# Attention and experts on one core: where VectorE makes its key additions, two normalisations and a reciprocal within a step

## The chip, the cores and the metric

The kernel runs on one core of a Trainium2 chip. The metric is the device time in microseconds, over several runs of the same program. Engines: TensorE (PE, with its weight loads as PEld), VectorE (DVE), ScalarE (ACT), GpSimd (POOL), SyncE (SP, which here only issues transfers). Each has its own queue and they meet in semaphores.

## The reference, cut to what matters

```
xn = layernorm(x)                                   # x: 8 batches, 1024 tokens, 256 wide
h  = layernorm(xn) * ln_scale + ln_bias
c_q, c_kv = h @ w_down_q.T, h @ w_down_kv.T         # 128 wide
q, k, v = up-projections, 16 heads of 64; q, k turned (rope)
attn = softmax(q @ k.T / 8)                         # 1024 x 1024 per head and batch
s = (attn @ v) @ w_out.T + xn
g = silu(ffn(xn))                                   # router, 8 experts, 2 a token, capacity 2561
return x + s * g
```

The change lies wholly in the attention. There a pair of heads is handled at a time, 8 pairs in 8 batches, 64 pairs.

## The kernel before, in words

Every engine has its program written out by hand, with semaphores. The attention loop has a body for each pair i (`body`, called by `run`), of eight steps g = 0..7. Work of four pairs runs in it side by side: scores, exponentials and values of pair i; the maxima and the low parts of pair i+1; the projections and rotations of pairs i+2 and i+3; denominators, reciprocals and output of pairs i-1 and i-2.

The softmax needs a maximum per query ahead of its exponentials, and it needs it over all keys of the row. It is taken from a second run of the product of query and keys, on 512 key pairs: TensorE writes the difference of two keys' scores into a PSUM bank `fr[h]` (`differ`, L1346), ScalarE takes its Relu in place (L1185), TensorE adds the second key's score (`add`, L1349), and VectorE reduces the bank to one column (`maximum`, L1019). There is one bank for each of the two heads of the pair, and one slot of 128 queries for each head per step.

In a step TensorE runs, in this order:
1. `step_x`: the differences of head 0 for this step's slot into `fr[0]` (waits for the last head 0 maximum, `s_tr[0]`), and the addition of head 1 for the slot before. Then VectorE can take the head 1 maximum of that slot.
2. the scores of units 2g and 2g+1 (L1326); a unit is 128 keys by 512 queries, both heads.
3. `step_y`: the addition of head 0 (waits for ScalarE, `s_pos[0]`), and the differences of head 1 into `fr[1]`. It waits for the head 1 maximum (`s_tr[1]`). Then VectorE can take the head 0 maximum.
4. a side job: in steps 1, 3, 5, 7 a projection (L1385), in 2 and 6 a transpose of the maxima (L1379), in 4 the denominators (L1395).
5. the values of two units of the step before (L1339).

ScalarE makes an exponential tile `ex[k]` for each unit (L1161). VectorE adds the eight tiles of each half of the queries into two accumulators (`add_keys`, L1032, 128x1024): keys 0 to 3 into one, 4 to 7 into the other, six additions a half, twelve a pair. The first of an accumulator adds two tiles; each of the others reads what the one before it wrote, and waits for it (`s_sum`). In an even step two additions fall due, in an odd step one. `exps` waits for the addition that read the tile it overwrites; POOL, behind the sixth addition of a half, adds the two accumulators with an accumulating transfer (L914), and the denominators wait for that.

The denominators go: matmul in step 4 of the next pair, a copy by ScalarE (`den_copy`, L1195), four transfers issued by SP that spread them over the partitions (L852), the reciprocal on VectorE (`recip`, L1043), a write to DRAM (L857) and four broadcast transfers back (L861). The pair after that, VectorE multiplies the copied output with it (`normalise`, L1050, once a half), and SP stores the result (L865). On SP's queue these stand behind the loads of a body: spread, store, broadcast.

VectorE's order within a step before the change: the head 1 maximum, the parts of step 0, 1, 3, 5 or 7 that make `kdif`, the key steps, the rotation products or a low part, all but the last of the due additions, the head 0 maximum, the last of the due additions, then a low part or a rotation product in steps 1, 3 and 5. The first normalisation stands at the end of step 4, the reciprocal and the second normalisation at the end of step 7.

Of the kernel before, what the change touches and what calls it, by code (L numbers as in the profile page):

```python
# [36 lines left out]
KT = S // P  # L37
# [15 lines left out]
class At:  # L53
# [13 lines left out]
    def next(self, d):  # L67
        return At(self.base, self.off + d)


def wait(eng, sem, value):
    if not (isinstance(value, int) and value <= 0):
        eng.wait_ge(sem, value)
# [644 lines left out]
def attend_parts(nc, ctx, below, bridge, io, scr, keep, pj, rt):  # L718


    with ExitStack() as tiles:
# [3 lines left out]
        UNITS = NH2 * KT  # L725
# [62 lines left out]
        def rotated(e, j, x):  # L788

            if isinstance(j.n(), int) and j.n() == 0:  # L790
                e.wait_ge(s_prod[x], 3)
            else:
                e.wait_ge(s_rot[x], j.n(32))

        def slot_of(i, g):

            return (i, g + 6) if g < 2 else (i.next(1), g - 2)
# [174 lines left out]
        def vector(e, ex_vector):  # L972
            def turn_cos(j, x):
                e.wait_ge(s_raw[x], j.n(2, 2))
                wait(e, s_hi[x], j.n())
                if x == Q:
                    wait(e, s_lo, j.n(2, -1))
                else:
                    wait(e, s_fold, j.n(1))
                    wait(e, s_step, j.n(2))  # L980
                    wait(e, s_far, j.n(1))
                e.tensor_tensor(out=rot[x][:, :], in0=raw[x][:, :], in1=cos[:, :], op=ALU.mult).then_inc(s_prod[x], 1)

            def turn_sin(j, x):

                rotated(e, j.next(-1), x)
                e.tensor_tensor(out=swp[x][:, :], in0=raw[x][:, :], in1=sin[:, :], op=ALU.mult).then_inc(s_prod[x], 1)  # L987
# [9 lines left out]
            def low(j, x):  # L997
                e.wait_ge(s_hi[x], j.n(1, 1))
                src = step if x == K else rot[Q]
                e.tensor_tensor(out=lo[x][j.u][:, :], in0=src[:, :], in1=hi[x][j.u][:, :].bitcast(F32), op=ALU.subtract).then_inc(s_lo, 1)  # L1000

            def fold(j):
                rotated(e, j, K)
                e.tensor_tensor(out=kdif[j.u][:, :], in0=rot[K][:, bank[0]], in1=rot[K][:, bank[1]], op=ALU.subtract).then_inc(s_fold, 1)

            def key_steps(j):

                rotated(e, j, K)
                wait(e, s_hi[K], j.n())
                wait(e, s_lo, j.n(2))  # L1010
                e.tensor_copy(step[:, 0:2 * P], rot[K][:, 0:2 * P]).then_inc(s_step, 1)
                e.tensor_tensor(out=step[:, 2 * P:], in0=rot[K][:, 2 * P:], in1=rot[K][:, 0:S - 2 * P], op=ALU.subtract).then_inc(s_step, 1)

            def maximum(j, k, h, ready):

                if k % QB == 0 and h == 0:
                    wait(e, s_tf, j.n(2, k // QB - 1))
                e.wait_ge(ready, j.n(NSLOT_Q, k + 2 - (h == 0)))
                e.reduce_max(mx[k // QB][:, h * QB + k % QB:h * QB + k % QB + 1], fr[h][:, :], AX.X).then_inc(s_tr[h], 1)  # L1019

            def add_keys(i, n, k):

                a, first = k // (KT // 2), k % (KT // 2) == 1
                e.wait_ge(s_exp, i.n(UNITS, KT * n + k + 1))
                acc = sums[n][a][i.u][:, :, :]
                if not first:
                    e.wait_ge(s_sum, i.n(2 * NADD, NADD * n + ADDED[k] - 1))
                elif a == 0:
                    wait(e, s_df, i.n(1, n - 1))
                else:  # L1030
                    wait(e, s_one[n], i.n(16))
                e.tensor_tensor(out=acc, in0=ex[k - 1][:, :, :] if first else acc, in1=ex[k][:, :, :], op=ALU.add).then_inc(s_sum, 1)  # L1032

            def additions(i, prev, g):

                j, u = (i, 2 * g - 2) if g else (prev, UNITS - 2)
                due = [(j, u // KT, m) for m in (u % KT, u % KT + 1) if j and m % (KT // 2)]
                return (due[:-1], due[-1:])

            def recip(i, halves=slice(0, 2), k=0):  # L1040
                e.wait_ge(s_denc, i.n(64, 32 * halves.stop))
                wait(e, s_recd, i.n(32))
                e.reciprocal(recc[:, :, halves, :], denc[:, :, halves, :]).then_inc(s_recc, 1)  # L1043

            def normalise(i, n):
                e.wait_ge(s_rec[n], i.n(32, 32))
                e.wait_ge(s_osb, i.n(2, n + 1))
                if n == 0:
                    e.wait_ge(s_store[i.u], i.same(16, 16))
                e.tensor_tensor(out=oT[i.u][:, bank[n]], in0=osb[n][i.u][:, :], in1=rec[n][:, :], op=ALU.mult).then_inc(s_ot, 1)  # L1050
# [39 lines left out]
            def body(i, prev, ahead):  # L1090
                one, two = i.next(1), i.next(2)
                older = prev and not (isinstance(i.n(), int) and i.n() < 2)
                more, most = ahead >= 1, ahead >= 2
                for g in range(NG):
                    if g < 3 or more:
                        maximum(*(slot_of(i, g - 1) if g else (i, 5)), 1, s_x)
                    if g == 0 and more:
                        fold(one)
                    if g == 1 and more:
                        key_steps(one)  # L1100
                    if g == 3 and most:
                        turn_cos(two, Q)
                    if g == 5 and most:
                        turn_cos(two, K)
                    if g == 7 and more:
                        low(one, K)
                    early, late = additions(i, prev, g)
                    for added in early:
                        add_keys(*added)
                    if g < 2 or more:  # L1110
                        maximum(*slot_of(i, g), 0, s_y)
                    for added in late:
                        add_keys(*added)
                    if g == 1 and more:
                        low(one, Q)
                    if g == 3 and most:
                        turn_sin(two, Q)
                    if g == 4 and older:
                        normalise(prev.next(-1), 0)
                    if g == 5 and most:  # L1120
                        turn_sin(two, K)
                    if g == 7 and prev:
                        recip(prev)
                    if g == 7 and older:
                        normalise(prev.next(-1), 1)
                    if not ahead:
                        ex_vector["early"](e, g)
                    if not prev and g < 7:
                        next(choice, None)
                    if not prev and g == 7:  # L1130
                        for _ in choice:
                            pass
                        e.memset(ones[:, :], 1.0)

            def tail(i):
                for n, k in ((1, KT - 2), (1, KT - 1)):
                    add_keys(i, n, k)
                for n in range(NH2):
                    normalise(i.next(-1), n)
                recip(i, slice(0, 1))  # L1140

            run(e, prologue, body, tail)
            last = At(0, NPAIR - 1)

# [1170 lines left out]
```

## Time and profile before

| | |
|---|---|
| median of 3 runs | 3696.93 us (3694.65 to 3699.7) |
| the profiled execution | 3694.65 us, its span 3693.1 us |
| TensorE busy | 3626.7 us, 98% |
| VectorE busy | 3198.4 us, 87% |
| ScalarE busy | 2773.1 us, 75% |
| GpSimd busy | 1198.0 us, 32% |
| granted TensorE clock, mean | 0.997 of full speed |

Busy shares are of the span. The attention loop takes the larger part of it, some 2400 us; the experts and the output follow. Matmuls are pipelined, and their ends in a trace are modelled, so for TensorE the starts say more than the lengths.

### The profile page before, as it was taken

How to read it: one execution, taken by the hardware profiler on the slowest of the kernel's cores; microseconds unless marked ns; L12 is line 12 of the kernel's file. 1: busy time of each engine (PE TensorE's matmuls, PEld its weight loads, DVE VectorE, ACT ScalarE, POOL GpSimd, SP SyncE). 2: the span in 40 equal slices, each digit the busy share in tenths (PEclk: the TensorE clock that was granted, in tenths of full speed). 3: DMA queues.
4: the chain of work that ended last, by engine and by line, in shares of the span. 5: the costliest groups of instructions: out<-in, count | busy, mean ns of one | idle time of the engine just before them, and what ended most of it. 6: DMA issues, size and time to landing. Idle time of an engine off the chain costs nothing. (4 is left out here: it accounts for less than half of the span.)

```text
span 3693.1 us, 76388 instructions
## 1 busy us (share of the span) xinstructions
PE 3626.7 (98%) x23848; PEld 2352.4 (64%) x23848; DVE 3198.4 (87%) x4340; ACT 2773.1 (75%) x4016; POOL 1198.0 (32%) x1178
## 2 busy tenths in 40 slices
PE   6989999999999999999999999999999999999999
PEld 5754444444444444444444444444699999999998
DVE  8868999999999999999999989999777777777799
ACT  5767888888888888887888888888766666666665
POOL 2202222222222222222222222223366666666400
PEclk9999999999999999999999999999999999999999
DMA  7975666666666666666666666665566666666798
GB/s 261 358 262 136 175 167 173 170 168 171 163 174 160 181 160 181 155 183 157 180 160 174 166 173 170 166 170 147 169 218 224 219 214 216 224 214 216 234 370 274
DMA packets 378435, 724.72 MB, mean 196 GB/s; under 512 B 105277, under 2 KB 253886, under 8 KB 342272
## 3 DMA queue, kind: packets, MB, share of 16 engines
q0 software_dynamic: 83504, 340.66, 35.8%
q1 hardware_dynamic: 292816, 382.71, 31.3%
q10 hardware_dynamic: 2048, 0.53, 0.1%
q8 instruction: 34, 0.56, 0.1%
q14 instruction: 33, 0.27, 0.0%
HBM read 453.60 MB, written 138.81 MB: 160 GB/s over the span
## 5 line engine op out<-in xcount | busy, mean ns | idle before, releaser
L1161 ACT ACTIVATE at_ex<-at_st 128x1024 f32<-128x1024 f32 x1024 | 1049.7, 1026 | 114.6 <-PE at_st L1326 101.3
L1339 PE MATMUL at_pv<-at_ex,at_v 128*64 128x512 f32 x4096 | 991.6, 605 | 0.0
L1019 DVE TENSOR_REDUCE at_mx<-at_fr 128x1 f32<-128x512 f32 x1024 | 705.4, 689 | 238.1 <-PE at_fr L1349 195.6
L1185 ACT ACTIVATE at_fr<-at_fr 128x512 f32<-128x512 f32 x1024 | 602.7, 589 | 290.2 <-PE at_fr L1349 244.9
L1339 PEld LDWEIGHTS at_pv<-at_ex,at_v 128*64 128x64 f32 x4096 | 248.4, 136 | 478.4 <-issue 463.0
L1032 DVE TENSOR_TENSOR at_sum<-at_sum,at_ex 128x1024 f32<-128x1024 f32 x448 | 544.9, 1216 | 3.7 <-ACT at_ex L1161 2.4
L1349 PE MATMUL at_fr<-at_kfar,at_qh 64*128 64x512 f32 x1024 | 460.0, 449 | 5.5 <-DVE at_mx L1019 5.0
L1346 PE MATMUL at_fr<-at_kdif,at_qh 64*128 64x512 f32 x1024 | 460.3, 449 | 3.5 <-DVEq L674 2.5
L1346 PEld LDWEIGHTS at_fr<-at_kdif,at_qh 64*128 64x128 f32 x1024 | 188.1, 184 | 416.4 <-issue 362.7
L1861 PE MATMUL ex_o<-ex_w,ex_hT 128*128 128x256 f32 x3408 | 426.0, 285 | 0.9 <-DVE ex_out L1726 0.9
L1845 PE MATMUL ex_h<-ex_xT,ex_w 128*128 128x256 f32 x3408 | 421.1, 283 | 1.8 <-ACT ex_hs L1801 1.5
L1845 PEld LDWEIGHTS ex_h<-ex_xT,ex_w 128*128 128x128 f32 x3408 | 414.1, 192 | 3.0 <-issue 2.6
L1861 PEld LDWEIGHTS ex_o<-ex_w,ex_hT 128*128 128x128 f32 x3408 | 413.2, 192 | 1.1 <-DVE ex_out L1726 1.1
L1326 PE MATMUL at_st<-at_qh,at_kh 64*128 64x512 f32 x2048 | 407.4, 394 | 5.4 <-DMA at_top<-at_mneg 5.1
L1326 PE MATMUL at_st<-at_ql,at_kh 64*128 64x512 f32 x2048 | 402.7, 389 | 0.0
L1326 PE MATMUL at_st<-at_qh,at_kl 64*128 64x512 f32 x2048 | 402.6, 389 | 0.0
L920 POOL DMA_DIRECT2D at_rotq<-at_swpq x126 | 111.4, 1031 | 842.2 <-DVE at_swpq L987 841.5
L1779 ACT ACTIVATE ex_w<-seam_stage 128x1024 fp32r<-128x1024 f32 x142 | 142.6, 1051 | 286.1 <-PE ex_o L1861 286.1
L1651 POOL DMA_INDIRECT scr_eo<-ex_out,mid_slots x142 | 253.2, 1783 | 215.6 <-DVE ex_out L1726 179.6
L1032 DVE TENSOR_TENSOR at_sum<-at_ex 128x1024 f32<-128x1024 f32 x224 | 272.4, 1216 | 1.7 <-ACT at_ex L1161 1.7
L914 POOL DMA_DIRECT2D at_sum<-at_sum x95 | 88.5, 931 | 519.2 <-DVE at_sum L1032 495.1
L1326 PEld LDWEIGHTS at_st<-at_qh,at_kl 64*128 64x128 f32 x2048 | 193.1, 185 | 45.6
(208 smaller groups left out, 6119.7 us busy)
## 6 DMA issues: line engine op xcount, KB each, us to landing
at_cq<-scr_c SPq DMA_DIRECT2D x62, 1024.0 KB, 6.3
at_ck<-scr_c SPq DMA_DIRECT2D x62, 1024.0 KB, 5.1
at_sum<-at_sum POOLq DMA_DIRECT2D x95, 512.0 KB, 6.1
scr_v<-pj_v SPq DMA_DIRECT2D x64, 512.0 KB, 6.9
at_v<-scr_v SPq DMA_DIRECT2D x64, 512.0 KB, 6.6
mid_rec<-scr_rec SPq DMA_DIRECT2D x256, 128.0 KB, 3.0
scr_o<-mid_oT SPq DMA_DIRECT2D x64, 512.0 KB, 3.1
at_rotq<-at_swpq POOLq DMA_DIRECT2D x126, 256.0 KB, 4.8
```

Source lines behind the costliest of these rows:

```text
L1019: e.reduce_max(mx[k // QB][:, h * QB + k % QB:h * QB + k % QB + 1], fr[h][:, :], AX.X).then_inc(s_tr[h], 1)
L1032: e.tensor_tensor(out=acc, in0=ex[k - 1][:, :, :] if first else acc, in1=ex[k][:, :, :], op=ALU.add).then_inc(s_sum, 1)
L1161: e.activation(ex[k][:, :, :], st[u % 2][:, :, :], ACT.Exp, scale=SCALE).then_inc(s_exp, 1)
L1185: e.activation(fr[h][:, :], fr[h][:, :], ACT.Relu).then_inc(s_pos[h], 1)
L1326: mm = e.matmul(st[u % 2][:, h, :], kk[rows[h], :] if t == 3 else kk[rows[h], keys], qq[rows[h], bank[n]], start=(t == 0 and kt < 2), stop ...
L1339: mm = e.matmul(pv[n][rows[h], :], v[i.u][:, kt, rows[h]], ex[kt][:, h, :], start=(kt == 0), stop=(kt == KT - 1))
L1346: return e.matmul(fr[h][:, :], query_tile(j, k, h), kdif[j.u][rows[h], :], start=True, stop=True)
L1349: return e.matmul(fr[h][:, :], query_tile(j, k, h), kfar[j.u][rows[h], :], start=False, stop=True, skip_group_check=True)
L1651: e.indirect_dma_start(out=scr["eo"], out_offset=bass.IndirectOffsetOnAxis(ap=slots[:, g * GT + c:g * GT + c + 1], axis=0), in_=out[g % 2] ...
L1779: e.activation(w2_half(a.u, 0, k), half2(raw2[a.u], k), ACT.Copy).then_inc(s_w2h, 1)
L1845: mm = e.matmul(phid[:, j, f % 2 * GP:(f % 2 + 1) * GP], w1[q][:, ws, f, k, :], xT[q][:, xs, k, :], start=(ws + xs + k == 0), stop=(ws == ...
L1861: mm = e.matmul(po[:, c, 0:D], hT[q][:, hh, f, c * P:(c + 1) * P], w2[q][:, ws, f, :], start=(hh + ws + f == 0), stop=(hh == 1 and f == NF ...
```

## The change

It reorders instructions on VectorE within the body of the attention loop, and adds or removes none. All due additions now stand behind the head 0 maximum. The first normalisation moves from the end of step 4 to ahead of the head 0 maximum of step 2, the second from the end of step 7 to ahead of the head 0 maximum of step 6, the reciprocal from the end of step 7 to the end of step 6.

```diff
-            def additions(i, prev, g):
-
-                j, u = (i, 2 * g - 2) if g else (prev, UNITS - 2)
-                due = [(j, u // KT, m) for m in (u % KT, u % KT + 1) if j and m % (KT // 2)]
-                return (due[:-1], due[-1:])
+            def add_two(i, u):
+
+                n, k = u // KT, u % KT
+                for m in (k, k + 1):
+                    if m % (KT // 2):
+                        add_keys(i, n, m)
...
+                    if g == 2 and older:
+                        normalise(prev.next(-1), 0)
                     if g == 3 and most:
                         turn_cos(two, Q)
                     if g == 5 and most:
                         turn_cos(two, K)
+                    if g == 6 and older:
+                        normalise(prev.next(-1), 1)
                     if g == 7 and more:
                         low(one, K)
-                    early, late = additions(i, prev, g)
-                    for added in early:
-                        add_keys(*added)
                     if g < 2 or more:
                         maximum(*slot_of(i, g), 0, s_y)
-                    for added in late:
-                        add_keys(*added)
+                    if g:
+                        add_two(i, 2 * g - 2)
+                    elif prev:
+                        add_two(prev, UNITS - 2)
                     if g == 1 and more:
                         low(one, Q)
                     if g == 3 and most:
                         turn_sin(two, Q)
-                    if g == 4 and older:
-                        normalise(prev.next(-1), 0)
                     if g == 5 and most:
                         turn_sin(two, K)
-                    if g == 7 and prev:
+                    if g == 6 and prev:
                         recip(prev)
-                    if g == 7 and older:
-                        normalise(prev.next(-1), 1)
```

In the tail the last two additions are written with the new helper, in the same order as before.

## Rows read from the trace of the kernel before

**Rows 1.** Busy time of each engine, 500 to 2500 us of the span.
```profile
core 0: us, PE busy (x) PEld busy (x) DVE busy (x) ACT busy (x) POOL busy (x), PEclk, DMA share, GB/s
500.00:2500.00 2000.00, 1996.68 (x11881) 978.81 (x11879) 1810.55 (x2141) 1627.42 (x2353) 502.17 (x596) 1.00 0.66 169
```

**Rows 2.** Waits of the weight loads, 500 to 2500: total, times, longest, us.
```profile
PEld at_fr L1346 <- issue: 304.3, 375, 0.8
PEld at_fr L1346 <- DVE at_mx L1019: 43.0, 53, 0.8
```

**Rows 3.** VectorE over one pair, and one Relu: start, length in us, idle before.
```profile
1524.46 0.24 DVE L1043 RECIPROCAL mid_recc<-mid_denc 128x16 f32<-128x16 f32 x1
...
1528.13 0.69 DVE L1019 TENSOR_REDUCE at_mx<-at_fr 128x1 f32<-128x512 f32 x1
...
1528.73 1.22 DVE L1032 TENSOR_TENSOR at_sum<-at_sum,at_ex 128x1024 f32<-128x1024 f32 x1
...
1530.15 0.69 DVE L1019 TENSOR_REDUCE at_mx<-at_fr 128x1 f32<-128x512 f32 x1 [0.20 <-PE at_fr L1349]
...
1530.67 0.61 ACT L1185 ACTIVATE at_fr<-at_fr 128x512 f32<-128x512 f32 x1
...
1539.18 0.69 DVE L1019 TENSOR_REDUCE at_mx<-at_fr 128x1 f32<-128x512 f32 x1 [0.56 <-PE at_fr L1349]
...
1546.04 0.69 DVE L1019 TENSOR_REDUCE at_mx<-at_fr 128x1 f32<-128x512 f32 x1 [0.23 <-PE at_fr L1346]
...
1558.24 0.69 DVE L1019 TENSOR_REDUCE at_mx<-at_fr 128x1 f32<-128x512 f32 x1 [0.55 <-PE at_fr L1349]
...
1561.72 0.25 DVE L1043 RECIPROCAL mid_recc<-mid_denc 128x16 f32<-128x16 f32 x1
1561.88 0.63 DVE L1050 TENSOR_TENSOR mid_oT<-mid_osb,mid_rec 128x512 f32<-128x512 f32 x1
```

**Rows 4.** TensorE, same pair: step_y of even steps, first matmul behind the odd ones'.
```profile
1527.42 0.39 PE L1349 MATMUL at_fr<-at_kfar,at_qh 64*128 64x512 f32 x1
...
1531.76 0.97 PE L1385 MATMUL at_pv<-at_ck,at_wk 128*128 128x512 f32 x3
...
1536.24 0.39 PE L1349 MATMUL at_fr<-at_kfar,at_qh 64*128 64x512 f32 x1
...
1540.68 0.97 PE L1385 MATMUL at_pv<-at_ck,at_wk 128*128 128x512 f32 x3
...
1545.61 0.39 PE L1349 MATMUL at_fr<-at_kfar,at_qh 64*128 64x512 f32 x1
...
1550.83 0.97 PE L1385 MATMUL at_pv<-at_cq,at_wq 128*128 128x512 f32 x3
...
1555.31 0.39 PE L1349 MATMUL at_fr<-at_kfar,at_qh 64*128 64x512 f32 x1
...
1559.74 0.97 PE L1385 MATMUL at_pv<-at_cq,at_wq 128*128 128x512 f32 x3
```

**Rows 5.** VectorE's timeline in the last pair and behind it.
```profile
2615.66 2.54 DVE L1032 TENSOR_TENSOR at_sum_odd<-at_sum_odd,at_ex 128x1024 f32<-128x1024 f32 x2
2618.12 1.22 DVE L1032 TENSOR_TENSOR at_sum<-at_ex 128x1024 f32<-128x1024 f32 x1
...
2656.53 2.35 DVE L1683 TENSOR_TENSOR ex_w<-seam_stage,ex_w 128x1024 fp32r<-128x1024 f32 x2
```

**Rows 6.** A late maximum and the matmul behind the step_y that it releases.
```profile
2581.64 0.68 DVE L1019 TENSOR_REDUCE at_mx<-at_fr 128x1 f32<-128x512 f32 x1
...
2582.44 0.18 PEld L1349 LDWEIGHTS at_fr<-at_kfar,at_qh 64*128 64x128 f32 x1 [0.47 <-issue]
...
2582.91 0.27 PE L1379 MATMUL at_pv<-keep_ident,at_mx 128*8 128x128 f32 x1
```

**Rows 7.** SP's transfers of broadcast and spread, and the page's time to landing.
```profile
1529.71 2.53 SPq L861 DMA_DIRECT2D mid_rec<-scr_rec  x4
...
1548.07 3.81 SPq L852 DMA_DIRECT2D mid_denc<-mid_den  x4
...
mid_rec<-scr_rec SPq DMA_DIRECT2D x256, 128.0 KB, 3.0
```

More of the change, by code:

```diff
@@ L1135, in tail @@
             def tail(i):
-                for n, k in ((1, KT - 2), (1, KT - 1)):
-                    add_keys(i, n, k)
+                add_two(i, UNITS - 2)
                 for n in range(NH2):
```

## The prediction

> **What bounds the kernel now.** I read the stretch view first, for the middle of the attention part [rows 1]. Of 2000 us TensorE is busy 1996.68 at a granted clock of 1.00 (the full 2.4 GHz), VectorE 1810.55. So TensorE sets the pace, and whatever the change does to VectorE only counts where it makes TensorE wait or spares it a wait. Second, the view of waits [rows 2] says how much there is to be spared. VectorE's maximum (L1019) is named as the releaser of 53 weight loads with 43.0 us. But the same load has 304.3 us "<-issue", with the same longest of 0.8 us: that is the idle time of the load path while the last long values matmuls run, not a stall. Third, the timelines of VectorE [rows 3] and TensorE [rows 4] over one head pair, which is where the change acts. The reciprocal comes round after 1561.72 - 1524.46 = 37.26 us [rows 3]: that is the time of a pair, and all pairs from the third on have it until the last few.
>
> The order to keep in mind in each step g: TensorE does step_x (the sum for head 1's previous maximum and the differences for head 0), the scores, step_y, a side matmul, the values. step_y overwrites head 1's bank, so it waits until VectorE's head 1 maximum, the first thing VectorE does in the step, has read it. That is the gate. VectorE now sits idle ahead of that maximum in the odd steps: 0.20 us in step 1, 0.56 in step 3, 0.55 in step 7 [rows 3]. That idle is all the slack there is ahead of the gate in those steps, besides what the scores give.
>
> **The change part by part.**
> First part, the order of the additions. In the even steps two additions fall due. Now one stands ahead of the head 0 maximum, in time in which that maximum can't run anyway, because its bank isn't ready before step_y. After the change both stand behind it. No work is added, but 1.2 us moves from a place where VectorE has to wait for TensorE to a place behind which the next step's gate stands. In the odd steps only one addition is due, and it stood behind the maximum before, so nothing changes there.
>
> What the block behind step_y costs, from the start of step_y's matmul:
> - to the maximum of its result 0.43 us (1545.61 [rows 4] to 1546.04, released by it after 0.23 us of idle [rows 3]);
> - the maximum, start to next start, 0.60 us (1528.13 to 1528.73 [rows 3]);
> - two additions back to back, the second reading what the first wrote. All four pairs are of this kind (keys 2 and 3, or 6 and 7, of a half). Before, a maximum always lay between. The last pair shows them together: x2 in 2.54 us of 1.22 each, and the next instruction starts 2.46 us after the first [rows 5]. Two 128x1024 operations without such a link take 2.35 together instead of 2.54 [rows 5], so two additions would then need 2.46 - 0.19 = 2.27. I take 2.46, the row of this very instruction;
> - then the head 1 maximum of the odd step and the release of step_y. One late pair shows that gate closed: maximum at 2581.64, the weight load at 2582.44 after 0.47 us of idle, the matmul behind step_y at 2582.91 [rows 6]: 1.27 us from the maximum's start.
> Sum: 0.43 + 0.60 + 2.46 + 1.27 = 4.76 us from step_y of the even step to the first matmul behind step_y of the odd one. Against it stand today's intervals [rows 4]:
> - step 0 to 1: 1527.42 to 1531.76, 4.34 us; late by 0.42
> - step 2 to 3: 1536.24 to 1540.68, 4.44; late by 0.32
> - step 4 to 5: 1545.61 to 1550.83, 5.22; not late, 0.46 to spare
> - step 6 to 7: 1555.31 to 1559.74, 4.43; late by 0.33
>
> Second part, the moved reciprocal. It goes from step 7 to behind the additions of step 6, and there it is 0.16 us more ahead of the gate (1561.72 to 1561.88 [rows 3]): step 7 is late by 0.49. It needs the spread denominators. Their four transfers are issued from 1548.07 in 3.81 us [rows 7], so by 1551.9; small transfers land in some 3 us (the 128 KB ones, 3.0 us [rows 7]), so about 1555. The reciprocal would come at about 1555.31 + 0.43 + 0.60 + 2.46 = 1558.8. Some 4 us of cover: no wait. Behind it on VectorE would stand the maximum of step 7, and behind that TensorE, if that cover were gone.
>
> Third part, the two normalisations. They go ahead of the head 0 maximum of steps 2 and 6. There the first addition has left a hole of 1.22 us (the length in rows 3), and the normalisation that takes its place is 0.63 long (1561.88 [rows 3]). So the head 0 maximum isn't later than now, and they cost nothing; what they leave behind is room in steps 4 and 7, between which and TensorE stands no gate without slack. If that hole were smaller than I read it, up to 0.6 us would come ahead of the two additions, in steps 2 and 6. The first one needs the broadcast reciprocals of the pair before last. Now they are issued from 1529.71 (2.53 us for the four [rows 7]), that is 5.0 us behind the end of the reciprocal, and land by some 1535.3. With the reciprocal about 3 us earlier in its pair they are in by 1532.5, before step_y of step 2 at 1536.24, ahead of which the normalisation will run; and SP no longer has to sit out the second normalisation before it stores and broadcasts. On SP the store and broadcast stand ahead of the next pair's loads, so these can only come earlier. POOL's accumulating transfer of the sums waits for the sixth addition of a half, which ends about 1 us later; its result is wanted steps later. Cost nothing, and no gain either, for TensorE waits for none of them.
>
> Sum: 0.42 + 0.32 + 0.49 = 1.23 us a pair. Steps behind the odd ones recover nothing of it, as TensorE has no idle to give back [rows 1]. It counts for the pairs from the third to the last but one, 61: 75 us. Pairs 1 and 2 wait for other work and the last has no such gates. The profiled execution's own time is 3694.65 us (span 3693.1), so 3770; the median of the runs shown is 2.3 above it, which is 3772.
>
> The bounds. Low: the additions need only 2.27, and the release is as quick as that of ScalarE's Relu, the other gate of step_y: it ends at 1530.67 + 0.61 = 1531.28 [rows 3], and the matmul behind step_y starts 0.48 us later [rows 4], where it is 0.59 behind the maximum's end in rows 6. Then each of the three costs 0.19 + 0.11 = 0.30 less, 0.33 us a pair, 20 us, 3717 from the median. One of the two alone: 0.66 to 0.90 a pair, 40 to 55 us. High: as much again the other way, 0.90 us a pair more, 55 us, 3827; I hold that far end for less likely than the low one, since both rows taken are already the dearer of two.
>
> A rule speaks for a smaller price of the pair. By the Trainium skill, "VectorE: DVE Perf Modes", section "The DRAIN you can't avoid", an operation waits for the pipe to empty either way and a semaphore between two adds nothing; by that rule the linked pair would take the 2.27 of the unlinked one, and the time would be the 3737 of the second rival below. The trace has 2.54 beside 2.35, so I don't follow it.
>
> **The rivals.**
> (a) The forecast, slower by 60 to 95 us: 0.62.
> (b) Linked additions are as quick as unlinked ones where a PSUM read follows. Then 0.23 + 0.13 + 0.30 = 0.66 us a pair, 40 us, 3737. For it: the 2.35 us row. Against it: the 2.54 us row, which is this instruction. With all that ends between 3705 and 3757: 0.22.
> (c) More than 95 us, because VectorE's lateness runs on from step to step (the odd steps are full: in steps 3 and 5 a rotation product stands behind the addition) or the store of the output collides with the accumulating transfers: 3790 to 3810. Against it: even step 4 to 5 has 0.46 us to spare. 0.07.
> (d) Faster. The one mechanism: the head 0 maximum comes earlier by 0.28 us in step 0 (1528.13 against 1527.42 + 0.43), and if the 43.0 us of loads released by it [rows 2] were a true gate of step_x, TensorE would win up to 0.28 x 61 = 17 us, 3678. It decides if that gate is later than the one of step_y. Against it: that load's idle is at most the same 0.8 us whether it is put down to VectorE or to issue, so it is the values matmuls that make it. 0.04.
> (e) No change: the gate isn't on TensorE's path, since the late load of one bank is made good inside the following values matmuls. Then 3697. Against it: rows 6, where the matmul behind it came late too. 0.05.
>
> **How the numbers follow.** (a) is the likeliest, 3772. The range takes in most of (b) and of (c): 3722 to 3808. Within 0.2% (7.4 us, about what a measurement of this kernel can tell from no change): (e) and a shade of the low end, 0.05; faster 0.04; slower 0.91.
>
> **What would show it.** In the profile after: TensorE busy less, or its waits for L1019 up from next to nothing at step_y's load; the pair 38.5 us instead of 37.26; x2 of L1032 in 2.54 us behind the head 0 maximum of every even step; idle of VectorE gone ahead of the head 1 maxima in steps 1, 3 and 7, and up ahead of the head 0 maxima. The reciprocal and the normalisations start without a wait for a transfer. Wrong would make it: a pair time of 37.26 (the gate is soft), late steps other than 1, 3 and 7, or a normalisation that waits for its reciprocals.

## The result, and the profile after

The changed kernel takes 3764.25 us (median of 4, 3763.82 to 3766.67) against 3697.12 before: 67.1 us more, ratio 1.0183 with a 95% interval of 1.0166 to 1.0201. The forecast was 3772, range 3722 to 3808. The profiled execution has a span of 3763.3 us, 70.2 more than before's.

Where it went, from the view of stretches, 500 to 2500 us of the changed kernel, beside [rows 1]:
```profile
core 0: us, PE busy (x) PEld busy (x) DVE busy (x) ACT busy (x) POOL busy (x), PEclk, DMA share, GB/s
500.00:2500.00 2000.00, 1979.73 (x11565) 957.48 (x11565) 1771.72 (x2083) 1589.96 (x2294) 515.24 (x572) 1.00 0.64 164
```
In the same 2000 us TensorE gets through 11565 matmuls instead of 11881, 2.7% fewer, at the same granted clock. Its busy time fell by only 17 us. Some 52 pairs lie in the stretch, and each is 1.14 us longer, some 59 us in all, so most of the loss doesn't show as idle. Ahead of step_y the matmuls of the scores are recorded 0.39 or 0.40 us long, but start 0.23 us apart (1530.76 and 1530.99), so a delay of up to 0.16 us leaves no gap; and the late matmul of step_y is itself recorded 0.47 us long in steps 3 and 7, where it was 0.39. The count shows the loss better than the busy share.

The waits at step_y in the same stretch, first in the kernel before (where L1349 is the later L1348, and this is its only row):
```profile
PEld at_fr L1349 <- ACT at_fr L1185: 13.6, 53, 0.3
```
and in the changed kernel:
```profile
PEld at_fr L1348 <- issue: 51.9, 104, 0.6
...
PEld at_fr L1348 <- ACT at_fr L1184: 30.9, 52, 0.6
...
PE at_fr L1348 <- DVE at_mx L1019: 10.0, 53, 0.2
PE at_fr L1348 <- issue: 8.3, 51, 0.2
```
The loads of step_y now wait three times a pair, in steps 1, 3 and 7, and before only in step 1, half as long. In step 1 the view names ScalarE's Relu, which had to be done too:
```profile
1530.57 0.61 ACT L1184 ACTIVATE at_fr<-at_fr 128x512 f32<-128x512 f32 x1
```
It ends at 1531.18, and the maximum that starts at 1530.75 (below) ends at 1531.43, 0.25 us later. Where a wait has two conditions, the name can be the wrong one.

VectorE over a pair, beside [rows 3] (step 0, 1, 2, 4, then 6 and 7):
```profile
1521.00 0.24 DVE L1044 RECIPROCAL mid_recc<-mid_denc 128x16 f32<-128x16 f32 x1
...
1527.75 0.69 DVE L1019 TENSOR_REDUCE at_mx<-at_fr 128x1 f32<-128x512 f32 x1 [0.79 <-PE at_fr L1345]
1528.36 2.47 DVE L1032 TENSOR_TENSOR at_sum<-at_sum,at_ex 128x1024 f32<-128x1024 f32 x2
1530.75 0.68 DVE L1019 TENSOR_REDUCE at_mx<-at_fr 128x1 f32<-128x512 f32 x1
...
1537.00 0.69 DVE L1019 TENSOR_REDUCE at_mx<-at_fr 128x1 f32<-128x512 f32 x1 [0.39 <-PE at_fr L1345]
...
1546.63 0.69 DVE L1019 TENSOR_REDUCE at_mx<-at_fr 128x1 f32<-128x512 f32 x1 [1.34 <-PE at_fr L1345]
...
1557.01 2.48 DVE L1032 TENSOR_TENSOR at_sum<-at_sum,at_ex 128x1024 f32<-128x1024 f32 x2
1559.40 0.24 DVE L1044 RECIPROCAL mid_recc<-mid_denc 128x16 f32<-128x16 f32 x1
1559.56 0.63 DVE L1019 TENSOR_REDUCE at_mx<-at_fr 128x1 f32<-128x512 f32 x1
```
VectorE's idle has moved. It had 0.20 to 0.56 us ahead of the head 1 maxima of steps 1, 3 and 7; now they follow the additions (in step 7 the reciprocal) without a gap, and the idle (0.79, 0.39, 1.34) stands ahead of the head 0 maxima, where it opens no gate of TensorE. The reciprocal comes round after 1559.40 - 1521.00 = 38.40 us instead of 37.26.

TensorE over the same pair, beside [rows 4], again step_y of the even steps and the first matmul behind step_y of the odd ones:
```profile
1527.30 0.39 PE L1348 MATMUL at_fr<-at_kfar,at_qh 64*128 64x512 f32 x1
...
1532.00 0.98 PE L1384 MATMUL at_pv<-at_ck,at_wk 128*128 128x512 f32 x3
...
1536.51 0.39 PE L1348 MATMUL at_fr<-at_kfar,at_qh 64*128 64x512 f32 x1
...
1541.27 0.96 PE L1384 MATMUL at_pv<-at_ck,at_wk 128*128 128x512 f32 x3
...
1546.20 0.39 PE L1348 MATMUL at_fr<-at_kfar,at_qh 64*128 64x512 f32 x1
...
1551.42 0.97 PE L1384 MATMUL at_pv<-at_cq,at_wq 128*128 128x512 f32 x3
...
1555.90 0.39 PE L1348 MATMUL at_fr<-at_kfar,at_qh 64*128 64x512 f32 x1
...
1560.77 0.96 PE L1384 MATMUL at_pv<-at_cq,at_wq 128*128 128x512 f32 x3
```

| interval | before | after | more | forecast |
|---|---|---|---|---|
| step 0 to 1 | 4.34 | 4.70 | 0.36 | 0.42 |
| step 2 to 3 | 4.44 | 4.76 | 0.32 | 0.32 |
| step 4 to 5 | 5.22 | 5.22 | 0 | 0 |
| step 6 to 7 | 4.43 | 4.87 | 0.44 | 0.49 |
| sum | | | 1.12 | 1.23 |

Over the whole loop, from the third `kdif` on VectorE to the one 61 pairs later, in the kernel before:
```profile
294.95 0.68 DVE L1004 TENSOR_TENSOR at_kdif<-at_rotk 128x512 fp32r<-128x512 f32 x1
...
2573.51 0.68 DVE L1004 TENSOR_TENSOR at_kdif<-at_rotk 128x512 fp32r<-128x512 f32 x1
```
and in the changed kernel:
```profile
296.99 0.68 DVE L1004 TENSOR_TENSOR at_kdif<-at_rotk 128x512 fp32r<-128x512 f32 x1
...
2639.51 0.68 DVE L1004 TENSOR_TENSOR at_kdif<-at_rotk 128x512 fp32r<-128x512 f32 x1
```
That is 2342.52 us against 2278.56: 64.0 of the 70.2 us. Of the rest 2.0 us lie ahead of this stretch, where the second pair lasts 46.56 us instead of 43.22, and 4.2 behind it; what makes these isn't shown. The 64.0 are less than 61 x 1.14 = 69.5, because before had some longer pairs too: its mean pair is 37.35, not 37.26. Experiment 2 says where these longer pairs are.

### The profile page after: what moved, and what is told of

Read it like the earlier page. It is cut to its first block and busy times, and to the rows that moved or that the text cites. A ratio compares the mean times of both kernels' runs of the same rounds, so it can differ in the third digit from the quotient of the medians.

```text
span 3763.3 us, 76388 instructions
## 1 busy us (share of the span) xinstructions
PE 3674.8 (98%) x23848; PEld 2361.9 (63%) x23848; DVE 3210.0 (85%) x4340; ACT 2778.0 (74%) x4016; POOL 1236.9 (33%) x1178
## 5 line engine op out<-in xcount | busy, mean ns | idle before, releaser
L1348 PE MATMUL at_fr<-at_kfar,at_qh 64*128 64x512 f32 x1024 | 469.4, 458 | 34.2 <-DVE at_mx L1019 21.0
L1345 PE MATMUL at_fr<-at_kdif,at_qh 64*128 64x512 f32 x1024 | 475.4, 464 | 3.5 <-DVEq L674 2.5
L1348 PEld LDWEIGHTS at_fr<-at_kfar,at_qh 64*128 64x128 f32 x1024 | 188.0, 184 | 127.3 <-issue 74.4
```

The lines of the kernel that those rows point to most:

```text
L1345: return e.matmul(fr[h][:, :], query_tile(j, k, h), kdif[j.u][rows[h], :], start=True, stop=True)
L1348: return e.matmul(fr[h][:, :], query_tile(j, k, h), kfar[j.u][rows[h], :], start=False, stop=True, skip_group_check=True)
```

## The experiments

All times are medians, beside runs of the kernel before on the same chip: 3692.99 for experiments 1 to 4, 3695.36 for 5 to 8, 3696.42 for 9 to 11. A ratio is to those. The three groups ran on three chips, and the changed kernel has its ratio of 1.0183 from a run of its own; so where a few us count, the time of a pair in the traces is the better witness.

**1. Only the additions.** The changed kernel with the reciprocal and both normalisations back where they were.
```diff
-                    if g == 2 and older:
-                        normalise(prev.next(-1), 0)
-                    if g == 6 and older:
-                        normalise(prev.next(-1), 1)
...
+                    if g == 4 and older:
+                        normalise(prev.next(-1), 0)
...
-                    if g == 6 and prev:
+                    if g == 7 and prev:
                         recip(prev)
+                    if g == 7 and older:
+                        normalise(prev.next(-1), 1)
```


> All additions behind the head 0 maximum; reciprocal and normalisations where they were before. Theory (the gate of step_y is late by the block of two additions): steps 0 to 1 and 2 to 3 as in the changed kernel (+0.36 and +0.32 us), step 6 to 7 only +0.28 because the reciprocal isn't in the block, and step 4 to 5 now late too, by about 0.1, as the normalisation stands in that block (0.43 + 0.60 + 2.39 + 0.60 + 1.27 = 5.29 against 5.22): 1.05 us a pair, 64 us, 3761. Rival (most of the loss comes from the moved reciprocal and stores): under 3720.

Measured 3789.46, ratio 1.0261 (1.0245 to 1.0277): slower than the whole change, and 28 us slower than expected. Steps 0 to 1 and 2 to 3 are at 4.69 and 4.76 as expected, 6 to 7 at 4.76 instead of 4.71; step 4 to 5 is 5.71 instead of 5.29, and those 0.42 us a pair are 26 of the 28. Cut from its timeline around that step, all engines:
```profile
1527.41 0.68 DVE L1051 TENSOR_TENSOR mid_oT<-mid_osb,mid_rec 128x512 f32<-128x512 f32 x1
1528.01 0.68 DVE L1019 TENSOR_REDUCE at_mx<-at_fr 128x1 f32<-128x512 f32 x1
...
1528.12 0.60 ACT L1189 ACTIVATE mid_osb<-at_pv 128x512 f32<-128x512 f32 x1 [1.72 <-DVE mid_oT L1051]
...
1528.62 0.59 ACT L1184 ACTIVATE at_fr<-at_fr 128x512 f32<-128x512 f32 x1
...
1529.26 0.18 PEld L1348 LDWEIGHTS at_fr<-at_kfar,at_qh 64*128 64x128 f32 x1 [0.65 <-ACT at_fr L1184]
...
1529.69 0.53 PEld L1384 LDWEIGHTS at_pv<-at_cq,at_wq 128*128 128x128 f32 x3 [0.24 <-issue]
```
The normalisation, now behind two additions, ends late. ScalarE's copy of the next output (`out_copy`) waits for it, since it overwrites the tile that the normalisation reads; the Relu of step 5 is queued behind that copy, and step_y waits for the Relu, which ends at 1529.21, where the maximum ends at 1528.69. So the move of the first normalisation is no side matter: without it the same additions cost another 0.49 us a pair.

**2. Only the moves.** Additions as before, the reciprocal and both normalisations moved.
```diff
+                    if g == 2 and older:
+                        normalise(prev.next(-1), 0)
...
+                    if g == 6 and older:
+                        normalise(prev.next(-1), 1)
...
-                    if g == 4 and older:
-                        normalise(prev.next(-1), 0)
...
-                    if g == 7 and prev:
+                    if g == 6 and prev:
                         recip(prev)
-                    if g == 7 and older:
-                        normalise(prev.next(-1), 1)
```


> The additions as before, only the two normalisations and the reciprocal moved. Theory: in step 6 the maximum of step 7 starts 0.1 us later than before, its end plus 0.59 is still ahead of the next matmul, so no gate closes: 3697, pair time 37.26 us. Rival (moved reciprocal, store and broadcast collide with other transfers): a good part of the 67 us, over 3720.

Measured 3704.19, ratio 1.0030 (1.0018 to 1.0042): a little slower, 11 us, where the theory had none. Many pairs are at 37.26 as expected, but others at 37.3 to 38.4, and the extra lies between step 7 and step 0. The waits of this kernel, 500 to 2500:
```profile
PE at_st L1326 <- DMA at_top<-at_mneg: 7.8, 17, 0.9
...
PEld at_st L1326 <- issue: 16.4, 29, 1.2
```
The scores of a pair's first unit wait for the transfer of the negated maxima into `top`. The two rows are partly the same events, once seen by the matmul and once by its load, so they don't add up. The changed kernel has none in this stretch. One late case of this kernel, all queues:
```profile
1190.09 1.54 SPq L857 DMA_DIRECT2D scr_rec<-mid_recc  x2
1190.51 1.20 ACTq L1206 DMA_DIRECT2D at_top<-at_mneg  x2
...
1195.20 0.49 PE L1326 MATMUL at_st<-at_qh,at_kh 64*128 64x512 f32 x2 [0.72 <-DMA at_top<-at_mneg]
```
Both rows are two transfers each, issued in turn. SP issues the first write of the reciprocals 0.42 us ahead of the first of the row of maxima. In the changed kernel, whose reciprocal comes behind two additions, the first write is issued 0.17 us after the first of the row, and ahead of its second (1560.25):
```profile
1559.63 1.20 ACTq L1205 DMA_DIRECT2D at_top<-at_mneg  x2
1559.80 1.22 SPq L857 DMA_DIRECT2D scr_rec<-mid_recc  x2
```

The kernel before has waits under the same names, but in another place:
```profile
PEld at_st L1326 <- issue: 6.6, 11, 1.0
PE at_st L1326 <- DMA at_top<-at_mneg: 3.1, 6, 0.7
```
All 11 lie between step 3 and step 4 and are for the row of the other half, issued 31.3 us behind the denominators, when the write of the reciprocals (17.3) is long gone. They are before's longer pairs. One case, all queues:
```profile
1685.19 0.61 SPq L845 DMA_DIRECT2D at_v<-scr_v  x1
...
1689.35 1.20 ACTq L1206 DMA_DIRECT2D at_top<-at_mneg  x2
...
1694.01 0.51 PE L1326 MATMUL at_st<-at_qh,at_kh 64*128 64x512 f32 x2 [0.69 <-DMA at_top<-at_mneg]
```
In each of the 11 pairs SP had issued the load of V (512 KB, 6.6 us to landing in the page's median) at 27.1 us or later, so that by this median it was still under way at 31.3. Some pairs with as late a load have no wait, and no experiment moved this load alone: a likely cause, not a shown one. In the kernel of this experiment SP issues the load of V at some 22 us, and there is no wait in that place.

**3. One step undone.** The changed kernel, in step 0 one addition again ahead of the maximum.
```diff
+                    if g == 0 and prev:
+                        add_keys(prev, 1, KT - 2)
                     if g < 2 or more:
                         maximum(*slot_of(i, g), 0, s_y)
...
                     elif prev:
-                        add_two(prev, UNITS - 2)
+                        add_keys(prev, 1, KT - 1)
```


> The changed kernel, but in step 0 one addition stands ahead of the head 0 maximum again. Theory (each step pays by itself): 0.36 us a pair less, 22 us, 3742; step 2 to 3 and 6 to 7 unchanged at 4.76 and 4.87. Rival (lateness runs on from step to step): the loss in steps 3 and 7 shrinks too, below 3735, or nothing comes back because another wait ends there: 3764.

Measured 3742.25, ratio 1.0134 (1.0119 to 1.0150), on the expected 3742. Step 0 to 1 is back at 4.35, steps 2 to 3 and 6 to 7 stay at 4.76 and 4.86, and the pair is 38.05 us instead of 38.40. Each gate pays for itself, nothing runs on.

**4. The reciprocal between the two additions of step 6.**
```diff
-                    if g:
+                    if g == 6 and prev:
+                        add_keys(i, 1, 2)
+                        recip(prev)
+                        add_keys(i, 1, 3)
+                    elif g:
                         add_two(i, 2 * g - 2)
...
-                    if g == 6 and prev:
-                        recip(prev)
```


> The changed kernel, but in step 6 the reciprocal stands between the two additions instead of behind them. Theory (the second of two linked additions waits for the first, 0.12 us more than its place in the queue costs, and the reciprocal takes 0.16): step 6 to 7 goes from 4.87 to 4.74, 0.13 us a pair, 8 us, 3756. Rival (a link between neighbours costs nothing): the order within the block doesn't matter, 3764.

The step itself came as the theory had it. VectorE's timeline:
```profile
1523.94 1.21 DVE L1032 TENSOR_TENSOR at_sum<-at_sum,at_ex 128x1024 f32<-128x1024 f32 x1
1525.07 0.24 DVE L1044 RECIPROCAL mid_recc<-mid_denc 128x16 f32<-128x16 f32 x1
1525.23 1.18 DVE L1032 TENSOR_TENSOR at_sum<-at_sum,at_ex 128x1024 f32<-128x1024 f32 x1
1526.33 0.68 DVE L1019 TENSOR_REDUCE at_mx<-at_fr 128x1 f32<-128x512 f32 x1
```
Two additions and a reciprocal take 2.39 us from start to next start, as long as the two additions alone in the changed kernel (1528.36 to 1530.75). The reciprocal fits into the gap that the link leaves, and step 6 to 7 is 4.75 instead of 4.87. But the kernel took 3772.58, ratio 1.0215 (1.0201 to 1.0229), 8 us more than the changed kernel instead of 8 less. The reciprocal is 1.25 us earlier, its write goes out about 1.1 us ahead of the row of maxima, and the waits between step 7 and step 0 of experiment 2 are here too (4.5 us in 13 and 12.6 in 28). The shortest pairs are 38.28 us, 0.12 less than in the changed kernel, and the mean is 38.50. So the expectation missed by the thing that experiment 2 shows, not by the step that it was about.

**5. The reciprocal back in step 7**, the rest as changed.
```diff
-                    if g == 6 and prev:
+                    if g == 7 and prev:
                         recip(prev)
```


> The changed kernel with the reciprocal back at the end of step 7. Theory: it leaves the block ahead of the gate of step 7, 0.16 us a pair, 10 us, 3754; step 6 to 7 at 4.71 us. Rival (the reciprocal's 0.16 us is hidden): 3764.

Measured 3756.87, ratio 1.0167 (1.0153 to 1.0180); step 6 to 7 at 4.76 instead of the expected 4.71, the pair at 38.27. The reciprocal costs 0.11 to 0.13 us a pair there, 7 us, and not its 0.16: the maximum behind it is the shorter one, 0.63 us (1559.56 above) where the others are 0.68 or 0.69.

**6. The same edit where there is slack.** The kernel of experiment 2, in step 4 alone both additions behind the maximum.
```diff
-                return (due[:-1], due[-1:])
+                return ([], due) if g == 4 else (due[:-1], due[-1:])
```


> The additions as before, except in step 4, where both stand behind the head 0 maximum; normalisations and reciprocal moved as in the changed kernel, so that step 4 holds nothing else. Theory: the same edit that costs 0.36 us in step 0 costs nothing here, since the block of 4.76 us fits in the 5.22 to the next gate: 3697, pair 37.26 us. Rival (two additions in a row behind the maximum cost something wherever they stand, by VectorE's longer work or by later exponentials): 0.3 us a pair, 3715.

Measured 3706.86, ratio 1.0033 (1.0021 to 1.0045), against 3704.19 for the kernel that it edits. Step 4 to 5 stays at 5.22, and the waits for the row are like those of experiment 2 (7.6 us in 17 and 16.6 in 29). The gate of step 5 stays open, as the theory had it. But the pairs without a wait are at 37.31 and not 37.26, 3 us a run, as in experiments 9 and 10; the 0.05 us lie between steps 2 and 4, and what makes them isn't shown.

**7 and 8. The Relu of step 1 ahead of the copy**, on the kernel before and on the changed one.
```diff
-                    if g == 1 and prev:
-                        out_copy(prev, 1)
...
                     if g < 2 or more:
                         gain(*slot_of(i, g), 0, s_x)
+                    if g == 1 and prev:
+                        out_copy(prev, 1)
                     exps(i, 2 * g)
```


> The kernel before with one ScalarE swap: in step 1 the Relu of head 0 goes ahead of the copy of the output bank (out_copy). Before, step_y of step 1 waits for that Relu (its load sat idle 0.26 us). Theory: the Relu ends 0.5 us earlier, the gate is open, the matmul behind step_y comes 0.11 us earlier, 62 pairs, 7 us: 3690. Rival: the copy is late then and the projection that overwrites its bank waits instead, no gain or a loss: 3697 or more.

> The changed kernel with the same ScalarE swap in step 1. Theory: there the maximum on VectorE closes the same gate later than the Relu (1531.43 against 1531.18 us), so taking the Relu away from it gives nothing: 3764. Rival (the two waits add up): 3757.

On the kernel before: 3689.76, ratio 0.9987 (0.9978 to 0.9996), pair 37.19, step 0 to 1 from 4.34 to 4.25. On the changed kernel: 3763.14, ratio 1.0185 (1.0169 to 1.0200), pair 38.37, next to no different. Its waits at step_y, 500 to 2500, no longer have a row for ScalarE, and they have the maximum twice as often:
```profile
PEld at_fr L1348 <- issue: 82.2, 156, 0.6
...
PE at_fr L1348 <- DVE at_mx L1019: 18.0, 104, 0.2
```
So in the changed kernel the maximum closes that gate, although its view of waits names the Relu.

**9 and 10. The moves taken apart**, each on the kernel before: the normalisations alone (the diff of experiment 2 without the reciprocal), and the reciprocal alone (`g == 7` to `g == 6` at `recip(prev)`, nothing else).


> Additions and reciprocal as before, only the two normalisations moved to steps 2 and 6. Theory formed from the run with all three moved (3704, with 46 waits of the scores for the transfer of the row of maxima): there the write of the reciprocals was issued 12.7 us behind the denominators, just ahead of the row of maxima at 13.1, and held it up. Here the write is issued at about 16.8, as before, so these waits go back to a handful and the time is 3695. Rival (the store of the output, issued at 9.7 instead of 16.8, is what collides): 3704.

> The kernel before with only the reciprocal moved to the end of step 6; the second normalisation stays in step 7. Theory: on SP the write of the reciprocals stands behind the store, which waits for that normalisation, so the write is issued at 16.8 us still, behind the row of maxima: 3695, a handful of waits. Rival (the earlier reciprocal itself, 0.16 us of VectorE ahead of step 7, costs the time): 3704.

The normalisations alone: 3689.18, ratio 0.9980 (0.9971 to 0.9989). The reciprocal alone: 3693.72, ratio 0.9989 (0.9980 to 0.9999). Neither alone makes the kernel slower; only together do they let the write of the reciprocals out 12.7 us behind the denominators, ahead of the row of maxima at 13.1. With the reciprocal alone the write stands behind the store on SP and goes out at 17.2, with the normalisations alone at 16.1, with the kernel before at 17.3. The waits for the row, 500 to 2500: with the normalisations alone one of 0.4 us is left,
```profile
PEld at_st L1326 <- issue: 0.4, 1, 0.4
```
with the reciprocal alone 0.7 us in 1 and 1.5 in 3. These few stand where before's stand, between steps 3 and 4, and there are none between 7 and 0. That there are fewer than in the kernel before, neither theory had said. With the normalisations alone SP issues its loads some 3 us earlier, that of V at 24 us. But the pair without a wait is 37.31 us in both, as in experiment 6, so that in the traces the loop with the normalisations alone is only 3.9 us shorter than before's.

**11. Normalisations moved and the Relu first**, on the kernel before.


> The normalisations moved and the Relu of step 1 ahead of the copy, both on the kernel before. Theory: only the Relu brings something, 0.08 us a pair and the 0.1 us of the wait, as it did alone: 3690, the pair 37.19 us. Rival (the earlier store frees SP for the loads and takes waits away too): below 3686.

Measured 3682.26, ratio 0.9960 (0.9946 to 0.9973). The rival was right: the two gains add up, no wait for the row is left in the stretch, and the pair is 37.19 nearly throughout. It is the fastest of all these kernels. That it was the earlier store that freed SP is the rival's word for it; what moved is SP's whole queue behind the store.

## Why the prediction came out, point by point

- **TensorE sets the pace, and the gate is the head 1 maximum ahead of step_y.** Shown: by the table above, by experiment 3 (undoing one step gives back that step's 0.36 us and no more), by 6 (where there is slack the same edit closes no gate), and by 8 (with the Relu out of the way the maximum is left as releaser).
- **Which steps are late: 0 to 1, 2 to 3, 6 to 7 and not 4 to 5.** Shown in the trace. That 4 to 5 is free rests on the normalisation being gone from step 4. The prediction took the room that it leaves in step 4 for worthless ("between which and TensorE stands no gate without slack"); this step failed. By its own terms the block would have been 4.76 + 0.60 = 5.36 us there, against 5.22. Experiment 1 measures 0.49 us a pair, most of it by a chain through ScalarE that the prediction didn't have.
- **The size of the block.** Forecast 0.43 + 0.60 + 2.46 + 1.27; measured in step 0: 0.45 + 0.61 + 2.39 + 1.25 = 4.70. The term that was mis-sized is the pair of linked additions. It had been read from the last pair, whose body is written out, and there it is still 2.54 to 2.56 us in the trace after; in the loop's body it is 2.47. That is 0.07 us less at each of three gates, 13 us a run. About half of it came back elsewhere: step_y to its maximum took 0.49 us in step 2 instead of 0.43 (1536.51 to 1537.00), and 0.50 in step 6. So the pair grew by 1.14 us, not by 1.23, in part because two misses went opposite ways.
- **A link between neighbours costs something.** Forecast 0.19, measured 0.12 (2.47 against the 2.35 of [rows 5]). The same loop body has an addition with an unlinked operation of the same size behind it:
```profile
1552.26 1.22 DVE L1032 TENSOR_TENSOR at_sum<-at_ex 128x1024 f32<-128x1024 f32 x1
1553.39 1.22 DVE L987 TENSOR_TENSOR at_swpk<-at_rawk,at_sin 128x1024 f32<-128x1024 f32 x1
```
That is 1.13 us from start to start, and again 2.35 for the two. Experiment 4 shows the link as a gap that a 0.16 us reciprocal fills for nothing. The Trainium skill ("VectorE: DVE Perf Modes", "The DRAIN you can't avoid") has a semaphore after each operation cost nothing extra; the trace disagrees where the very next operation waits on it. Rival (b), linked additions as quick as unlinked ones, is refuted.
- **The reciprocal, 0.16 us.** Measured 0.11 to 0.13 by experiment 5, with the time of a pair. Its denominators were there in time: no wait for them in the trace, as forecast.
- **Nothing of SP's and the transfers' order matters.** This failed too, in two places. Between steps 3 and 4 the moved normalisations, alone on the kernel before, take away nearly all of its waits for the row of maxima (experiment 9). Between steps 7 and 0 the moved reciprocal makes new ones where its write goes out ahead of the row (experiments 2, 4 and 6: 17, 13 and 17 waits of the matmul in the stretch, where the kernel before has none). In the changed kernel the first write is issued 0.17 us after the first transfer of the row, and there are none in either place.
- **All pairs at 37.26 us.** The prediction read this of all pairs from the third to the last few. The mean is 37.35, and the 61 x (37.35 - 37.26) = 5.5 us of before's longer pairs are gone from the changed kernel, a gain that the sum didn't have. The moved normalisations needn't be the reason: experiment 1, where nothing but the additions is moved, has none of these waits either. There, as in the changed kernel, the late gate of step 3 gives the row more time, 3.33 us at the least from its second transfer to the scores, where before has 3.02.
- **The sum as a whole.** The forecast was 61 x 1.23 = 75 us, all of it in these 61 pairs. In the traces they cost 61 x 1.14 - 5.5 = 64.0, and what lies ahead of them and behind adds 2.0 and 4.2, for which the sum had nothing: 70.2. The median is up by 67.1. That the time came out within 8 us of the forecast is so in part luck, since misses of 5.5 and 5.5 us one way met one of 6.2 the other way.
- **Rivals (c), (d), (e).** No lateness ran on (experiment 3), and the changed kernel shows no wait for a transfer of the row or the store. The head 0 maximum of step 0 does come earlier, 0.45 us behind step_y where it was 0.71, but TensorE wins nothing by it: from the matmul behind step_y of step 1 to step_y of step 2 it takes 4.51 us, and before 4.48. And (e) falls with the table: every late gate is a longer interval of TensorE.

## What to carry to other kernels

On an engine that is only 90% busy, as VectorE is here, the place of its idle time can count more than its amount: look for the instruction that opens the bounding engine's next gate, and fill the idle that lies ahead of something that gates nothing. Before work is moved behind such an instruction, add up the block from the start that releases it to the gate, step by step; where one step has 0.46 us to spare and its neighbour none, the same edit closes no gate in one and is dear in the other. And a moved operation takes its transfer along: see what that is now issued just ahead of.

## What had not been expected of the hardware

- A write of reciprocals in two transfers of 4 KB, the first issued 0.4 us ahead of the first of two transfers of 2 KB from another engine's queue, went with waits of TensorE of up to 0.9 us for the later ones, 17 over 53 pairs (experiment 2). With the first write 0.17 us behind the first of the others, and the rest issued in turn, it went with none (the changed kernel, experiment 3) or one (experiment 8). The Trainium skill ("DMA: Bandwidth & Descriptors", "Queues, rings and completion order") says that the increment of a transfer's semaphore lands only after every earlier write of the same DMA engine, across its queues. That would fit, but no run here tells it from plain queueing.
- The same two linked additions take 2.47 us in the loop's body and 2.54 to 2.56 in pairs whose body is written out. Why stays open.
- With the reciprocal alone moved (experiment 10) the waits between steps 3 and 4 are fewer than before too, 3 loads instead of 11, though SP's loads go out hardly earlier. Why stays open, as does whether the load of V makes these waits.
